# Turning attention probabilities on VectorE, with four row tiles behind them, and another order around the expert search

## The chip, the cores and the metric

The kernel runs on one core of one Trainium2 chip. The time is the device time of one execution in microseconds (us); three executions of the kernel before gave a median of 831.52 (830.76 to 831.57). Engines are TensorE (PE; its weight loads are the rows PEld), VectorE (DVE), ScalarE (ACT), GpSimd (POOL) and the queue engine SyncE (SP), which issues most DMAs.

## The reference, cut to what matters

```
kv = linear_bn(x, kv_w, ...).reshape(64, 196, 12, 32 + 64)      # x: 64 images x 196 positions x 96
q  = linear_bn(x[every 2nd row and column], q_w, ...)           # 64 x 49 x 12 x 32
attn = softmax(einsum('bqhd,bkhd->bhqk', q, k) * 32**-0.5 + attention_biases[:, bias_idxs])
h  = linear_bn(hard_swish(einsum('bhqk,bkhd->bqhd', attn, v).reshape(64, 49, 768)), proj_w, ...)
h  = h + retention(layernorm(h))                                # 64 x 49 x 128, 8 heads of 16
t  = layernorm(h).reshape(3136, 128)
p  = softmax(t @ gate_w);  scores, tok = top_k(p.T, 196)        # 16 experts, 196 tokens each
for e: y = (gelu(t[tok[e]] @ w1[e] + b1[e]) @ w2[e] + b2[e]) * scores[e];  out.at[tok[e]].add(y)
return h + out + gelu(t @ sw1 + sb1) @ sw2 + sb2
```

All arithmetic in the parts named here is fp32.

## The kernel before

The program is written out engine by engine: each engine has its own list of instructions, and semaphores alone order them (`wait_ge` waits, `then_inc` counts up). Nothing reorders a list, so an instruction that waits holds back all that stand behind it on its engine.

**Attention** goes over 32 pairs of images (`NP`), image A = 2i and image B = 2i+1 of pair i. One image has 12 heads x 49 queries = 588 rows of scores over 196 keys, cut into 5 chunks of 118 rows (the last 116). The projections are folded: `q_product` (L1055) makes q of both images, `g_product` (L1069) multiplies it by the key weights, 12 products of 32 rows that lie on three 32-row tiles of the array, and `copy_g` (L727, DVE) puts that into `g_t`. Per image then: `s_product` (L1082) makes the scores straight from `x_t`; `add_bias` (L711, DVE) adds the bias and takes the row extremum; `exps` (L455, ACT) makes exp with its row sum; `row_sums` (L735, DVE) inverts the sums of two chunks at a time; POOL scales the rows (L373); `turn_probs` (L1097, PE) transposes them in ten pieces; `copy_pt` (L721, DVE) copies three groups out of PSUM into `p_t`; `px_product` (L1106) makes probabilities times x, four products of 98 rows by 294 columns; `copy_px` (L467, ACT) copies it in two halves. Once a pair: `o_product` (L1122), 12 products of 64 by 98 in two column tiles; `relu` (L475, ACT) and `hard_swish` (L744, DVE) over 588 columns; `project` (L1113) and `take_h` (L739, DVE) of the pair before. The pairs are software-pipelined: the orders stand in the functions `body` of PE, ACT and DVE. A product of fp32 runs as two passes, so the profile counts two matmuls for each.

**Retention** follows in 8 groups of 4 pairs (`NG`). Its last rounds serve only the second layernorm and the gate's logits (`turn_hn`, `logits`).

**Search, shared expert.** The 196 best tokens of each expert are found by a search of 15 steps on DVE, each with one small PE product for totals (`total`, L1369). Between the totals PE works through the shared expert in 64 pieces (`shared_piece`), three a step; `S1`, `S2`, `S3`, `S4` say how many are done before the sums for ties (L1410), before the slots are transposed, and at the end. POOL adds the residual to each of the 8 groups (`add_residual`, L408), and SP sends them out. DVE then builds token lists for experts 0 to 7 (group 0) and 8 to 15 (group 1) from one-hot numbers (L951 to L991), with `list_product` (L1430) and `pick_slots` (L1438) on PE.

**Experts.** POOL gathers the tokens by indirect DMA (L421) and adds the result to the output by indirect DMA (L429), two each per expert. Four buffers go round (`RING`). PE transposes the tokens (`turn_tok`), and does `hidden` and `output`. Before the loop over the experts, the order of the first of them is written out: turn 0, hidden 0, `list_product(1)`, turn 1, hidden 1, `pick_slots(1)`, turn 2, output 0, hidden 2, turn 3, output 1. POOL gathers three experts, waits until the shared output is in DRAM, gathers the fourth, and scatters expert 0.

Of the kernel before, what the change touches and what calls it, by code (L numbers as in the profile page):

```python
# [12 lines left out]
ALU = mybir.AluOpType  # L13
# [8 lines left out]
C = 96  # L22
# [7 lines left out]
CR = -(-ROWS // CH)  # L30
# [46 lines left out]
def build(nc, d, out):  # L77
    with ExitStack() as ctx:
# [11 lines left out]
        s_bank, t_bank, m_bank = bank[0:3], bank[3:5], bank[5:8]  # L90
# [65 lines left out]
        x_n = [sb(f"x_n{p}", [HALF, 4, CA]) for p in range(2)]  # L156
        q_t = sb("q_t", [QR, HCH, T2])
        g_t = sb("g_t", [CA, 2, ROWS])
        probs = sb("probs", [CR, 2, CH, N])
        neg_max = sb("neg_max", [CR, 2, CH])  # L160
        p_t = sb("p_t", [HALF, 2, ROWS])
        px_t = sb("px_t", [CA, H, T2])
        p_sum = sb("p_sum", [CR, 2, CH])
        p_rec = sb("p_rec", [CR, 2, CH])
        o_u = sb("o_u", [128, 2, 3 * T2])
        three = sb("three", [128, 1])
        a_t = [sb(f"a_t{p}", [128, 2, 3 * T2]) for p in range(2)]
# [87 lines left out]
        t_ready, pt_copied = sem("t_ready"), sem("pt_copied")  # L255
# [11 lines left out]
        with nc.Block() as block:  # L267
            @block.sync
            def _(sp):
# [38 lines left out]
                with sp.Fori(1, NP // 2) as j:  # L308
                    for p in range(2):
# [3 lines left out]
                        sp.wait_ge(o_ready, 2 * i - 2)  # L313
# [28 lines left out]
            def _(pool):  # L342
                for p in range(2):
                    if p:
                        pool.wait_ge(ones_set, 3 * p)
                    nc.gpsimd.memset(x_t[p][C:CA, :], 1.0).then_inc(ones_set, 1)
                    pool.wait_ge(ones_set, 3 * p + 1)
                    nc.gpsimd.memset(x_s[p][C:CA, :], 1.0).then_inc(ones_set, 1)
                    pool.wait_ge(ones_set, 3 * p + 2)
                    nc.gpsimd.memset(x_n[p][:, :, C:CA], 1.0).then_inc(ones_set, 1)  # L350
                pool.wait_ge(ones_set, 6)
                nc.gpsimd.memset(ones[:], 1.0).then_inc(ones_made, 1)

# [12 lines left out]
                def normalise_probs(k, kp):  # L366

                    for t in range(3):
                        pool.wait_ge(rec_done, 3 * k + t + 1)
                        pool.sem_inc(pool_waited, 1)  # L370
                        for c in range(2 * t, min(2 * t + 2, CH)):
                            m = chunk_rows(c)
                            ins = nc.gpsimd.tensor_scalar(probs[0:m, kp, c, :], probs[0:m, kp, c, :], p_rec[0:m, kp, c:c + 1], 0.0,  # L373
# [37 lines left out]
                with pool.Fori(0, NG // 2) as j:  # L411
                    for p in range(2):
                        add_residual(2 * j + p, p)
# [29 lines left out]
            def _(act):  # L443
# [6 lines left out]
                def exps(k, kp, chunks=range(CH)):  # L450

                    for c in chunks:
                        m = chunk_rows(c)
                        act.wait_ge(ttr_done, CH * k + c + 1)
                        nc.scalar.activation(probs[0:m, kp, c, :], probs[0:m, kp, c, :], ACT.Exp,  # L455
# [3 lines left out]
                def copy_q(i):  # L459

                    act.wait_ge(q2_ready, i + 1)
                    nc.scalar.copy(q_t[:], t_bank[1][0:QR, 0:HCH * T2].rearrange("p (c t) -> p c t", c=HCH)).then_inc(q2_copied, 1)
# [1119 lines left out]
```

## Time and profile before

| | us |
|---|---|
| median of 3 runs | 831.52 |
| the profiled execution | 831.37 |
| its span | 829.6 |
| PE busy | 719.4 (87%) |
| DVE busy | 467.0 (56%) |
| ACT busy | 361.2 (44%) |
| POOL busy | 270.5 (33%) |

Busy is the time in which an engine has an instruction under way. A matmul's duration in the trace includes its way through the array, so consecutive ones overlap, and what one costs is read from start to start. The granted clock is the share of TensorE's 2.4 GHz: 1.00, or 0.50 for 1.2 GHz.

### The profile page before, as it was taken

What the parts mean: (1) busy time and instruction counts of PE and PEld (TensorE: products, weight loads), DVE (VectorE), ACT (ScalarE), POOL (GpSimd) and SP (SyncE); (2) the same over time, 40 slices, a digit from 0 to 9 for tenths busy, and PEclk for the clock granted to TensorE, in tenths of its full rate; (3) what the DMA queues carried; (4) which work ended last, traced back from release to release, by engine and by line L of the source; (5) the groups of instructions that cost most, each with busy time, mean ns of one, the idle gap of its engine ahead of it and who ended that gap; (6) DMA issues with size and microseconds to landing.
All of it is one profiled execution on the core that took longest, in us unless ns stands there. A gap on an engine that the chain in (4) does not pass through costs nothing.

```text
span 829.6 us, 22108 instructions
## 1 busy us (share of the span) xinstructions
PE 719.4 (87%) x7494; PEld 593.8 (72%) x7494; DVE 467.0 (56%) x1867; ACT 361.2 (44%) x1103; POOL 270.5 (33%) x457
## 2 busy tenths in 40 slices
PE   5999999999999999999999967989856995676671
PEld 5978888888888888888888744666644775676561
DVE  6575757576666676666666654575545869011110
ACT  0355555555555555555554425564413331132220
POOL 2133333333332323232323200231311114377774
PEclk9999999999999999999999979797956998688986
DMA  8511100010001010101010000000004201055531
GB/s 215 119 33 25 26 24 25 24 25 24 25 18 31 16 33 16 33 16 33 16 26 23 8 1 2 3 4 2 3 0 139 85 26 31 25 139 119 126 78 17
DMA packets 45323, 33.86 MB, mean 41 GB/s; under 512 B 23744, under 2 KB 39535, under 8 KB 45277
## 3 DMA queue, kind: packets, MB, share of 16 engines
q1 hardware_dynamic: 40156, 29.80, 13.5%
q0 software_dynamic: 5120, 3.42, 3.0%
q8 instruction: 32, 0.52, 0.3%
q14 instruction: 15, 0.12, 0.0%
HBM read 28.18 MB, written 5.02 MB: 40 GB/s over the span
## 4 chain that ended last, share of the span: by engine, by line
PE 72%; DVE 11%; POOL 5%; DMA 4%; issue 4%; ACT 3%; SPq 0%; POOLq 0%; DVEq 0%
PE psum L1106 16%; PE psum L1082 13%; PE psum L1097 8%; PE psum L1113 5%; PE psum L1122 5%; PE psum L1069 3%; POOL out_dram L429 3%; PE psum L1055 3%; DMA out_dram<-y,idx_all 2%; PE psum L1457 2%; PE psum L1382 2%; PE psum L1468 2%; PE psum L1374 2%; PE psum L1283 1%; PE psum L1307 1%
## 5 line engine op out<-in xcount | busy, mean ns | idle before, releaser
L373 POOL TENSOR_SCALAR probs<-probs,p_rec 118x196 f32<-118x196 f32 (+1 forms) x320 | 133.3, 429 | 326.0 <-DVE p_rec L735 326.0
L455 ACT ACTIVATE probs<-probs,neg_max 118x196 f32<-118x196 f32 (+1 forms) x320 | 143.5, 449 | 83.3 <-DVE neg_max L711 83.3
L1106 PE MATMUL psum<-p_t,x_n 98*97 98x294 f32 x512 | 141.7, 419 | 2.8 <-issue 1.7
L1082 PE MATMUL psum<-x_t,g_t 97*118 97x196 f32 (+1 forms) x640 | 123.7, 333 | 0.0
L721 DVE COPY p_t<-psum 98x472 f32<-98x472 f32 (+1 forms) x192 | 102.4, 561 | 30.1 <-PE psum L1097 28.2
L711 DVE CUSTOM_DVE_ANT_0 probs<-psum,bias_neg 118x196 f32<-118x196 f32 (+1 forms) x320 | 100.0, 358 | 34.3 <-PE psum L1082 33.5
L1106 PEld LDWEIGHTS psum<-p_t,x_n 98*97 98x97 f32 x512 | 81.9, 165 | 43.3 <-issue 10.3
L1082 PEld LDWEIGHTS psum<-x_t,g_t 97*118 97x118 f32 (+1 forms) x640 | 102.9, 183 | 0.1
L1097 PE MATMUL psum<-ident,probs 118*98 118x118 f32 (+1 forms) x640 | 87.5, 267 | 9.0 <-DVE p_t L721 8.6
L467 ACT COPY px_t<-psum 97x294 f32<-97x294 f32 x128 | 52.2, 408 | 80.1 <-PE psum L1106 75.8
L1097 PEld LDWEIGHTS psum<-ident,probs 118*98 118x98 f32 (+1 forms) x640 | 68.4, 128 | 22.3 <-issue 10.0
L735 DVE RECIPROCAL p_rec<-p_sum 118x2 f32<-118x2 f32 (+1 forms) x192 | 30.5, 159 | 58.5 <-ACT probs L455 58.5
L455 ACT ACTIVATION_READ_ACCUMULATOR probs<-probs,neg_max 118x1 f32 (+1 forms) x320 | 60.1, 188 | 0.0
L429 POOL DMA_INDIRECT out_dram<-y,idx_all x32 | 49.5, 1547 | 27.8 <-DVE y L1016 13.7
L727 DVE COPY g_t<-psum 97x392 f32<-97x392 f32 x96 | 51.9, 550 | 2.7 <-PE psum L1069 2.7
L1013 DVE TENSOR_TENSOR y<-psum,b 98x128 f32<-98x128 f32 x32 | 7.8, 286 | 75.2 <-PE psum L1468 59.8
L1113 PE MATMUL psum<-proj,a_t 128*98 128x128 f32 x384 | 49.7, 279 | 0.4 <-DVE h_all L739 0.4
L1113 PEld LDWEIGHTS psum<-proj,a_t 128*98 128x98 f32 x384 | 42.9, 165 | 4.4 <-DVE h_all L739 0.6
L1122 PEld LDWEIGHTS psum<-px_t,v_aug 97*64 97x64 f32 x768 | 34.2, 136 | 14.5 <-ACT px_t L467 13.5
L744 DVE SCALAR_TENSOR_TENSOR a_t<-o_u,psum 128x588 f32<-128x588 f32 x32 | 24.6, 767 | 34.0 <-ACT o_u L475 34.0
L1122 PE MATMUL psum<-px_t,v_aug 97*64 97x98 f32 x768 | 41.4, 256 | 0.0
L1457 PE MATMUL psum<-tok_t,w 128*128 128x196 f32 x128 | 33.4, 419 | 7.1 <-ACT tok_t L620 6.2
(207 smaller groups left out, 1057.4 us busy)
## 6 DMA issues: line engine op xcount, KB each, us to landing
w<-in_w_dram SPq DMA_DIRECT2D x32, 256.0 KB
x_t<-in_x_t_dram SPq DMA_DIRECT2D x32, 147.0 KB, 2.2
x_n<-in_x_dram SPq DMA_DIRECT2D x32, 147.0 KB
idx_b<-in_idx_dram SPq DMA_DIRECT2D x7, 525.2 KB
prob_rows<-rows SPq DMA_DIRECT2D x1, 1764.0 KB
out_dram<-out_g SPq DMA_DIRECT2D x8, 196.0 KB
x_s<-in_x_s_dram SPq DMA_DIRECT2D x32, 36.8 KB, 1.7
b<-in_b_dram SPq DMA_DIRECT2D x16, 49.0 KB
```

The source lines that it names most:

```text
L373: ins = nc.gpsimd.tensor_scalar(probs[0:m, kp, c, :], probs[0:m, kp, c, :], p_rec[0:m, kp, c:c + 1], 0.0, ALU.mult, ALU.add)
L429: nc.gpsimd.indirect_dma_start(out=out, out_offset=bass.IndirectOffsetOnAxis(ap=idx_all[:, e // EG, s, e % EG:e % EG + 1], axis=0), in_=y[ ...
L455: nc.scalar.activation(probs[0:m, kp, c, :], probs[0:m, kp, c, :], ACT.Exp, bias=neg_max[0:m, kp, c:c + 1], scale=-1.0, accum_out=p_sum[0: ...
L467: nc.scalar.copy(px_t[:, a * 6:(a + 1) * 6, b * NQ:(b + 1) * NQ], o[0:CA, 0:6 * NQ].rearrange("p (h q) -> p h q", h=6)).then_inc(px_copied, 1)
L711: ins = nc.vector.tensor_tensor_reduce(out=probs[0:m, kp, c, :], in0=s_bank[c // 2][0:m, (c % 2) * N:(c % 2 + 1) * N], in1=bias_neg[0:m, c ...
L721: nc.vector.tensor_copy(p_t[:, :, 2 * CR * t:2 * CR * t + w], t_bank[(3 * kk + t) % 2][0:HALF, 0:4 * CR].rearrange("p (s r) -> p s r", s=2 ...
L727: nc.vector.tensor_copy(g_t[:, :, 4 * g * NQ:4 * (g + 1) * NQ].rearrange("p b (h q) -> p h b q", h=4), m_bank[g][0:CA, 0:4 * T2].rearrange ...
L1082: ins = nc.tensor.matmul(s_bank[c // 2][0:m, (c % 2) * N:(c % 2 + 1) * N], g_t[:, b, c * CR:c * CR + m], x_t[p][:, b * N:(b + 1) * N], sta ...
L1097: ins = nc.tensor.transpose(t_bank[(f0 + t) % 2][0:HALF, o:o + m], probs[0:m, kp, c, s * HALF:(s + 1) * HALF], ident[0:m, 0:m])
L1106: ins = nc.tensor.matmul(banks[a][0:CA, 0:6 * NQ], x_n[p][:, 2 * b + s, :], p_t[:, s, a * 6 * NQ:(a + 1) * 6 * NQ], start=(s == 0), stop=( ...
L1113: ins = nc.tensor.matmul(m_bank[2][0:T2, 0:D], a_t[p][:, c // 3, (c % 3) * T2:(c % 3 + 1) * T2], proj[:, c, :], start=(c == 0), stop=(c == ...
L1122: ins = nc.tensor.matmul(m_bank[a][lo:lo + VD, (h // 2) * T2:(h // 2 + 1) * T2], v_aug[:, 6 * a + h, :], px_t[:, 6 * a + h, :], start=True ...
```

## The change

The chunks become 128 rows (four of 128, one of 76), padded to 7 x 32 = 224 keys, so that rows and keys fall into blocks of 32 by 32. VectorE's 32 by 32 block transpose turns the probabilities, SBUF to SBUF, in three instructions an image (448, 448 and 224 columns; `turn_probs` is now a DVE function). The ten PE transposes and the three PSUM copies go. The product with x then has 32 keys in each step: 7 steps x 4 row tiles = 28 products an image of 97 output rows by 160 columns (128 on the fourth tile), each row tile with its own PSUM bank. For this x is loaded in an arrangement padded by the host with its column of ones, once for each of the four groups of 32 partitions, so four DMAs of 174 KB a pair stand for one of 147 KB. `copy_px` is one ACT copy of 640 columns over four banks. The middle third of `g_t` is copied by ACT (`copy_g_mid`). `o_product`, `relu` and `hard_swish` work per image, on 49 and 294 columns, and all three `body` orders are new. POOL clears the padding at the start.

Around the search, four pieces of the shared expert move into the end of retention, and `S1` to `S3` change; with the renumbering, 47 pieces stand before the sums for ties where 53 did, and 9 where 7 did behind the slots. POOL gathers four experts and only then adds the last two residuals. On PE, `list_product(1)` stands ahead of the first tokens, and `output(0)` ahead of `hidden(1)`.

Of the diff, the new functions and orders (lines taken away are left out where the text above tells of them; indentation is cut by eight):

```diff
-            sp.dma_start(x_n[p][:, :, 0:C],
-                         d["x"][ds(i * 2, 2)].rearrange("b (s p) c -> p (b s) c", s=2)).then_inc(xn_in[p], 16)
+            for r in range(RB):
+                sp.dma_start(x_b[p][SQ * r:SQ * (r + 1)], d["x_b"][ds(i, 1)].rearrange("i a b j c -> (i a) b j c")).then_inc(xn_in[p], 16)
...
-        for e in range(RING - 1):
+        for e in range(RING):
             gather(e)
+        for p in range(2):
+            add_residual(NG - 2 + p, p)
         for p in range(2):
             pool.wait_ge(out_sent[p], 16 * NG // 2)
         for e in range(E):
-            if e + RING - 1 < E:
+            if e >= 1 and e + RING - 1 < E:
...
+        def copy_g_mid(i, o=s_bank[1]):
+            act.wait_ge(g_ready, i + 1)
+            nc.scalar.copy(g_t[:, :, 4 * NQ:8 * NQ].rearrange("p b (h q) -> p h b q", h=4),
+                           o[0:CA, 0:4 * T2].rearrange("p (h b q) -> p h b q", h=4, b=2)).then_inc(g_mid, 1)
+        def copy_px(k, b):
+            act.wait_ge(px_ready, k + 1)
+            nc.scalar.copy(px_t[:, b, :].rearrange("p (c r x) -> p c r x", c=CH, r=RB),
+                           psum[0:CA, 3:3 + RB, 0:CH * SQ].rearrange("p r (c x) -> p c r x", c=CH)).then_inc(px_copied, 1)
...
         def body(i, first=False, last=False):
+            exps(2 * i + 1, 1, range(0, 2))
+            if not first:
+                relu(2 * i - 1)
+            exps(2 * i + 1, 1, range(2, 3))
             if not last:
                 copy_q(i + 1)
+            exps(2 * i + 1, 1, range(3, CH))
+            copy_px(2 * i, 0)
             if not last:
+                copy_g_mid(i + 1)
+                exps(2 * i + 2, 0, range(0, 1))
+            relu(2 * i, first)
             if not last:
+                exps(2 * i + 2, 0, range(1, 2))
+            copy_px(2 * i + 1, 1)
             if not last:
+                exps(2 * i + 2, 0, range(2, CH))
...
+        def turn_probs(k, b, t, first=False):
+            dve.wait_ge(norm_done, 3 * k + t + 1)
+            if not first and t == 0:
+                dve.wait_ge(px_ready, k - 1)
+            m = CR if t < 2 else LAST * SQ
+            n = min(2 * t + 2, CH)
+            nc.vector.transpose(p_t[b][0:m, 2 * t:n, :].rearrange("p c k -> p (c k)"),
+                                probs[0:m, b, 2 * t:n, :].rearrange("p c k -> p (c k)")).then_inc(pt_ready, 1)
...
         def body(i, p, first=False, last=False):
+            add_bias(2 * i + 1, 1, first=first, chunks=range(0, 2))
+            row_sums(2 * i, 0, 1)
+            turn_probs(2 * i, 0, 0, first=first)
+            add_bias(2 * i + 1, 1, chunks=range(2, 4))
+            row_sums(2 * i, 0, 2)
+            turn_probs(2 * i, 0, 1)
+            add_bias(2 * i + 1, 1, chunks=range(4, 5))
+            if not first:
+                hard_swish(2 * i - 1, 1 - p, 1)
             row_sums(2 * i + 1, 1, 0)
+            turn_probs(2 * i, 0, 2)
+            row_sums(2 * i + 1, 1, 1)
+            row_sums(2 * i + 1, 1, 2)
             if not last:
                 copy_g(i + 1, 0)
                 copy_g(i + 1, 2)
             if not first:
                 take_h(i - 1)
+            for t in range(3):
+                turn_probs(2 * i + 1, 1, t, first=first)
+            if not last:
+                add_bias(2 * i + 2, 0)
+            hard_swish(2 * i, p, 0)
+            if not last:
+                row_sums(2 * i + 2, 0, 0)
...
+        def px_product(k, b, p, i, first=False):
+            pe.wait_ge(pt_ready, 3 * k + 3)
+            if b == 0:
+                pe.wait_ge(xn_in[p], loaded(i, p, RB))
+            if not first:
+                pe.wait_ge(px_copied, k)
+            for j in range(KS):
+                for r in range(RB):
+                    n = CH if r < LAST else CH - 1
+                    ins = nc.tensor.matmul(px_bank[r][0:CA, 0:n * SQ], x_b[p][SQ * r:SQ * (r + 1), b, j, :],
+                                           p_t[b][SQ * r:SQ * (r + 1), 0:n, j * SQ:(j + 1) * SQ], start=(j == 0), stop=(j == KS - 1))
+            ins.then_inc(px_ready, 1)
...
+        def o_product(k, b):
+            pe.wait_ge(px_copied, k + 1)
+            for h in range(H):
                 lo = VD * (h % 2)
+                ins = nc.tensor.matmul(o_bank[lo:lo + VD, (h // 2) * NQ:(h // 2 + 1) * NQ], v_aug[:, h, :], px_t[:, b, h * NQ:(h + 1) * NQ],
                                        start=True, stop=True)
             ins.then_inc(o_ready, 1)
...
         def body(i, p, first=False, last=False):
+            s_product(2 * i + 1, 1, p)
+            if not first:
+                pe.wait_ge(a_ready, 2 * i - 1)
+                o_product(2 * i - 1, 1)
             if not last:
+                q_product(i + 1, 1 - p)
+            px_product(2 * i, 0, p, i, first=first)
             if not last:
+                g_product(i + 1)
             if not first:
                 project(i - 1, 1 - p)
+            if not last:
+                s_product(2 * i + 2, 0, 1 - p, i + 1)
+            if not first:
+                pe.wait_ge(h_copied, i)
+            o_product(2 * i, 0)
+            px_product(2 * i + 1, 1, p, i)
...
+            if i == NG + 1:
+                shared_hidden(0, 0)
+                shared_hidden(0, 1)
...
+        shared_hidden(0, 2)
+        shared_hidden(0, 3)
...
-        S1, S2, S3, S4 = PIECES * STEPS, PIECES * STEPS + 8, PIECES * STEPS + 12, 2 * HC * NG
+        S1, S2, S3, S4 = PIECES * STEPS, PIECES * STEPS + 2, PIECES * STEPS + 6, 2 * HC * NG - HC
...
+        list_product(1)
         turn_tok(0, 0)
         hidden(0, 0, first=True)
-        list_product(1)
+        pick_slots(1)
         turn_tok(1, 1)
+        output(0, 0, first=True)
         hidden(1, 1)
-        pick_slots(1)
         turn_tok(2, 2)
-        output(0, 0, first=True)
+        output(1, 1)
         hidden(2, 2)
         turn_tok(3, 3)
```

## Rows read from the trace of the kernel before

**Rows 1.** Windows, one pair: engine busy (count), granted clock, DMA.
```profile
303.49:317.48 13.99, 13.94 (x126) 11.58 (x124) 9.19 (x37) 7.50 (x26) 4.17 (x10) 1.00 0.10 24
```

**Rows 2.** Timeline, TensorE, that pair: start, duration, engine, line, operation.
```profile
303.49 1.55 PE L1113 MATMUL psum<-proj,a_t 128*98 128x128 f32 x12
...
304.88 0.84 PE L1055 MATMUL psum<-x_s,wq_t 97*96 97x98 f32 x8
...
305.56 1.84 PE L1082 MATMUL psum<-x_t,g_t 97*118 97x196 f32 x10
...
307.24 0.97 PE L1097 MATMUL psum<-ident,probs 118*98 118x118 f32 x8
...
308.14 0.94 PE L1069 MATMUL psum<-q_t,k_aug 32*97 32x98 f32 x24
...
309.01 0.40 PE L1097 MATMUL psum<-ident,probs 116*98 116x116 f32 x2
...
314.18 2.15 PE L1106 MATMUL psum<-p_t,x_n 98*97 98x294 f32 x8
...
316.26 1.29 PE L1122 MATMUL psum<-px_t,v_aug 97*64 97x98 f32 x24
...
317.48 0.79 PE L1113 MATMUL psum<-proj,a_t 128*98 128x128 f32 x5
```

**Rows 3.** Timeline, VectorE, the same pair.
```profile
302.27 0.17 DVE L735 RECIPROCAL p_rec<-p_sum 118x2 f32<-118x2 f32 x1 [1.04 <-ACT probs L455]
...
307.26 0.36 DVE L711 CUSTOM_DVE_ANT_0 probs<-psum,bias_neg 118x196 f32<-118x196 f32 x1
...
307.55 0.36 DVE L711 CUSTOM_DVE_ANT_0 probs<-psum,bias_neg 118x196 f32<-118x196 f32 x1
```

**Rows 4.** Groups by line and shape: busy, mean ns, idle before.
```profile
L455 ACT ACTIVATE probs<-probs,neg_max 118x196 f32<-118x196 f32 x256 | 114.7, 449 | 83.3 <-DVE neg_max L711 83.3
...
L721 DVE COPY p_t<-psum 98x472 f32<-98x472 f32 x128 | 77.0, 643 | 27.8 <-PE psum L1097 27.8
...
L467 ACT COPY px_t<-psum 97x294 f32<-97x294 f32 x128 | 52.2, 408 | 80.1 <-PE psum L1106 75.8
...
L721 DVE COPY p_t<-psum 98x232 f32<-98x232 f32 x64 | 25.4, 397 | 2.2 <-PE psum L1097 0.3
...
L475 ACT ACTIVATE o_u<-psum,three 128x588 f32<-128x588 f32 x32 | 24.0, 752 | 12.7 <-PE psum L1122 12.7
```

**Rows 5.** Timeline, end of the search to the first expert.
```profile
678.31 0.95 DVE L939 TENSOR_TENSOR_SCAN scan_e<-equal 128x392 f32<-128x392 f32 x1
...
681.84 0.28 PE L1410 MATMUL psum<-col,same_expert 128*128 128x1 f32 x2
...
689.59 7.94 POOL L408 TENSOR_TENSOR out_g<-out_g,h_all 98x512 f32<-98x512 f32 x2 [6.17 <-ACT out_g L610]
...
694.26 1.74 DVE L954 TENSOR_SCALAR part<-slot 98x256 int32<-98x256 int32 x1
...
704.42 1.87 POOL L421 DMA_INDIRECT tok<-prob_rows,idx_all  x1 [6.89 <-DVE idx_all L991]
...
709.13 0.59 PE L1448 MATMUL psum<-ident,tok 98*128 98x98 f32 x2 [7.69 <-DMA tok<-prob_rows,idx_all]
...
713.11 3.29 PE L1430 MATMUL psum<-hot_b,hot_a 98*13 98x16 f16 x239
...
719.22 2.95 PE L1457 MATMUL psum<-tok_t,w 128*128 128x196 f32 x8 [0.46 <-issue]
...
727.01 1.58 POOL L429 DMA_INDIRECT out_dram<-y,idx_all  x1 [11.79 <-DVE y L1016]
```

**Rows 6.** Windows, retention (first two) and experts.
```profile
514.00:516.00 2.00, 0.21 (x8) 0.21 (x12) 1.83 (x9) 0.84 (x3) 0.00 (x0) 1.00 0.00 0
516.00:518.00 2.00, 2.00 (x38) 1.62 (x31) 1.39 (x4) 1.47 (x4) 0.00 (x0) 0.60 0.00 0
780.00:790.00 10.00, 6.32 (x44) 5.74 (x45) 1.64 (x8) 3.29 (x10) 8.16 (x7) 1.00 0.62 144
```

More of the change, by code:

```diff
@@ L702, in add_bias @@
                 def add_bias(k, kp, first=False, chunks=range(CH)):
-                    if not first and 0 in chunks:
-                        dve.wait_ge(t_ready, 3 * k - 3)
+                    if first and 0 in chunks:
+                        dve.wait_ge(pads_set, 2)
+                    elif 0 in chunks:
+                        dve.wait_ge(pt_ready, 3 * k - 3)
                     for c in chunks:
@@ L745, in hard_swish @@
+                def hard_swish(k, p, b):
+                    dve.wait_ge(u_ready, k + 1)
+                    nc.vector.scalar_tensor_tensor(out=a_t[p][:, :, b * NQ:(b + 1) * NQ], in0=o_u[:].rearrange("p (c q) -> p c q", c=6), scalar=6.0,
+                                                   in1=o_bank[:, 0:6 * NQ].rearrange("p (c q) -> p c q", c=6),
                                                    op0=ALU.min, op1=ALU.mult).then_inc(a_ready, 1)
                 def body(i, p, first=False, last=False):
[L748 to L750 removed]
@@ L761, in body @@
-                    row_sums(2 * i + 1, 1, 2)
-                    if not last:
-                        copy_g(i + 1, 2)
-                    for t in range(2):
-                        copy_pt(2 * i + 1, 1, t)
-                    if not last:
-                        add_bias(2 * i + 2, 0, chunks=range(0, 2))
-                    copy_pt(2 * i + 1, 1, 2)
-                    if not last:
-                        add_bias(2 * i + 2, 0, chunks=range(2, CH))
-                        for t in range(3):
-                            row_sums(2 * i + 2, 0, t)
@@ L823, in _ @@
                 sum_parts(4)
-                for g in range(3):
-                    copy_g(0, g)
+                for g in (0, 2):
+                    copy_g(0, g, m_bank)
                 hot(6)
@@ L1142, in body @@
-                    px_product(2 * i, 0, p, s_bank, before_px0)
-                    turn_probs(2 * i + 1, 1, 3, groups=range(0, 2))
-                    if not last:
-                        pe.wait_ge(g_copied, 3 * (i + 1) + 3)
-                        s_product(2 * i + 2, 0, 1 - p, px_out=4 * i, chunks=range(0, 2))
-                    turn_probs(2 * i + 1, 1, 3, groups=range(2, 3))
-                    if not last:
-                        s_product(2 * i + 2, 0, 1 - p, px_out=4 * i, chunks=range(2, CH))
@@ L1200, in _ @@
                         ins.then_inc(bias_turned, 1)
-                s_product(0, 0, 0, first=True, chunks=range(0, 4))
+                s_product(0, 0, 0, 0, chunks=range(0, 4))
                 pe.wait_ge(bias_dve, 2)
                 pe.wait_ge(bias_act, 1)
-                s_product(0, 0, 0, first=True, chunks=range(4, CH))
+                s_product(0, 0, 0, 0, chunks=range(4, CH))
                 pe.wait_ge(weights_copied, 6)
@@ L1494 @@
 WTS2 = 22 * 16
-def chunk_cols(t):
-    return sum(chunk_rows(c) for c in range(2 * t, min(2 * t + 2, CH)))
 def constants():
```

239 lines of the change are left out of this document (86 added, 153 removed).

## The prediction

> **What bounds the kernel now.** I read three views in this order: the windows, to see which engine is full in which stage; the timeline of one pair, for what each step costs; the timeline from the search to the experts. In attention PE is full: in a pair of 13.99 us it is busy 13.94, DVE 9.19, ACT 7.50, POOL 4.17, at clock 1.00 [rows 1]. From start to start [rows 2] the first s_product costs 1.68, the first eight transpose passes .90, g_product .87, a px_product 2.08, o_product 1.22, project 1.39 and q_product .68. 32 such pairs are over half of the time, so the question is whether another engine's order takes over when PE's work shrinks. Behind attention the bound alternates between DVE and PE (search, lists), and from the first scatter at 727.01 to the end POOL issues almost without a break [rows 5, 6].
>
> **The change, part by part: PE's work.** Removed are 20 transpose passes a pair, (.90 / 8) x 20 = 2.25 us [rows 2]. What replaces the px products is not in the trace; its nearest row is g_product, 32-row products on three row tiles. Its 24 passes of 98 columns take .87 with the change of tiling, and .70 from the first start to the last (.94 less .24 for one pass, which is what the q row gives: .84 less 7 x .085), so .70 / 23 = 30 ns each [rows 2]. One pass alone streams its columns at the rate that the 97-row products show: 2.08 us for 8 passes of 294 columns, less .12 for the change of tiling behind it, gives .245 a pass or .83 ns a column, 82 ns for 98. Three tiles at 82 / 30 = 2.7 work nearly threefold, at some 3 ns a pass over the ideal 27. An image now has 14 passes x (3 x 160 + 128 columns) = 8512 columns, 7.1 us in a single stream. Four tiles in perfect step are bound by those with 160 columns: 14 x .133 = 1.87 us. If a fourth tile adds nothing, 7.1 / 2.7 = 2.63. I take 1.87 plus 56 x .003 = 2.0, nearest to the row of g. The Trainium skill (TensorE: Matmul & The Clock Gate, Part 3, Measured speedup vs the span model) gives 3.07 times for four row tiles, which would be 2.3 us; three tiles here do better than that proportion.
>
> The o product has 24 passes an image of 49 columns. Its row is 1.22 for 24 passes of 98 [rows 2], 1.10 without the change of tiling, 46 ns each where two tiles would ideally give 41. Bounds for 49 columns are half of that, .55, and all of it, 1.10; weight loads of 64 columns remain, so I take .74, and .86 with the change of tiling. PE per pair is then 1.80 (s) + .86 (o) + .80 (q) + 2.0 + .87 (g) + 1.39 + 1.80 (s) + .86 + 2.12 = 12.5 us, against 14.0. By PE alone 1.5 us a pair would go, 46 us in all.
>
> **The change: what waits instead.** Take t = 0 where s_product of image B starts, right behind the px product of the last pair. ACT's order is now copy_px, exp of A's chunks 2, 3, 4, exps of B. The copy has 640 columns over four banks; 294 took .41 and 588 over two banks .75 [rows 4], a slope of 1.17 ns, so .81 (bounds .65 and 1.1). It starts at .10; exp 2 runs .91 to 1.36, exp 3 to 1.81, and with its accumulator's read its sum is there at 1.90. Only then can DVE invert the sums of group 1; POOL scales them by 3.1.
>
> DVE's order from there to px_product(A): the inverse, turn 0, add_bias 2 and 3, the inverse, turn 1, add_bias 4, hard_swish, an inverse, turn 2. Pitches: an add .29 [rows 3]. A copy has .159 fixed plus 1.02 ns a column, from .643 for 472 and .397 for 232 [rows 4], and the next instruction starts .07 before its end, as .36 against .29 shows [rows 3]. No row shows DVE's transpose. The copies out of PSUM are the nearest rows: 448 columns at their rate cost .62, .54 in pitch; the last 224 cost .39 to the end. From below it could be a third less (.36), from above twice (1.1). hard_swish of 294 columns is .39 in pitch, an inverse .07. The sum is .07 + .54 + .58 + .07 + .54 + .29 + .39 + .07 + .39 = 2.94, so turn 2 ends at 4.84 and px_product(A) starts at 4.90. PE has done s, o and q by 3.46: it stands idle 1.4 us in every pair. The DVE microarchitecture page of the Trainium skill (Vector Engine (DVE) Microarchitecture Reference, The reshape front-end and per-opcode configuration) lets a transpose stream one element per cycle and lane; that agrees with the rate I took, and would leave the sum as it is.
>
> From 4.90 PE runs 2.0 (px A), .87 (g), 1.39 (project), 1.80 (s of A'), .86 (o), 2.12 (px B) = 9.04. Three waits on this stretch have cover: copy_g 0 and 2 on DVE and the middle one on ACT end at about 8.6 and 9.1, and s of A' wants them from 9.16; take_h ends at 9.8, o(A) wants it at 10.96; the turns of B end near 11.2, px(B) wants them at 11.8. If DVE's turns cost over .2 us more, the last cover goes too. The pair is 4.90 + 9.04 = 13.94, against 13.99 now: 31 x .05 = 1.6 us less. The loop ACT copy, exps, DVE, PE has taken PE's place as the bound, and the 1.5 us that PE saves go into its new idle time.
>
> The last pair holds DVE's layernorm block in both kernels. With the block ahead of a longer serial chain (turns, px, copy_px, o, relu, hard_swish, project one after the other) I put it 1 us later. The x DMAs (695 KB instead of 147 a pair) move 50 GB/s more beside 24 at a DMA share of .10 [rows 1], issued a whole pair ahead by SP: nothing on the path; queued behind them on SP is only the next pair's x_t, issued as early. POOL's clearing of padding lies under the start's DMAs. Attention in sum: -0.6 us.
>
> **Search and first expert.** (a) The sums for ties start at 681.84 although DVE's scans end at 679.26 [rows 5]; PE is in the shared expert. Six pieces fewer stand ahead, so the product falls under the scans: 2.6 us, and .9 for the four products themselves, 3.5 in all. The four pieces moved lie where PE waits for the layernorm. (b) For group 1 DVE's `part` takes 1.74 while POOL adds residuals for 7.94 [rows 5]; both adds go behind the gathers. That frees some 2.9 us of DVE, but two more pieces stand ahead of the list product, so I count only .7: the first gather is at 700.2 instead of 704.42. (c) Tokens arrive 4.7 us after the first gather (709.13). Then before stood turn and hidden 0 (4.0 us to 713.11), the list product and turn 1 (6.1 to 719.22), hidden 1, pick, turn 2 (about 3.9), and output, y and scatter issue (3.9) to 727.01 [rows 5]. Now the list product runs while the tokens are fetched, ends about 1.1 after their arrival, and hidden 1 is behind output 0: 700.2 + 4.7 + 1.1 + 4.0 + 1.6 + 3.9 = 715.5. POOL has eight gathers (10.4), two adds (under 3) and the store of the output (about 2.5) first: 716.1. The scatter starts near 716.5, 10.5 us earlier, and as POOL then issues a scatter pair and a gather pair per expert at a rate that this doesn't touch, all of it reaches the end. If a later expert's products are late instead, 6 remain; nothing of it can be negative unless the search is disturbed.
>
> **Sum.** The profiled execution took 831.37, .15 below the median shown. 831.4 - .6 - 10.5 = 820.3; I say 820.
>
> **Rivals.** *R1, the loop is shorter than I sum:* copy_px at .65, turns at .45, px at 1.87. The pair becomes 13.4 to 13.5, attention -16: 804. For it: PE's own work is 12.5. Against: nothing in the rows is that short.
> *R2, slower, DVE's turns:* a turn of 448 at .85 instead of .54 in pitch. On the path lie two and a half of them: +.78, and B's turns come .2 too late: +.95 a pair, +29 us, 849. It decides from +.37 a pair, where the 11 us are used up: .15 a turn. For it: no row shows the operation, and it works in blocks. Against: it has one input and the copies' volume.
> *R3, slower, four row tiles:* px at 2.3 to 2.63: +.6 to +1.26 a pair, 839 to 859. For it: 97 outputs go to four banks at once, which nothing does now. Against: three do at 2.7. It decides from .19 an image.
> *R4, the clock:* PE idle 1.4 to 1.9 us in each pair beside row-tiled work. In retention a stretch of 2 us with PE busy .21 was followed by clock .60 [rows 6]; with the experts PE is busy .63 and the clock stays 1.00 [rows 6]. If every pair lost 1.5 us so, 867.
> *R5, only the tail disappoints:* 826.
>
> **Chances.** Forecast (812 to 829) .42; R1 .15; R2 .16; R3 .13; R4 .07; R5 .07. The range 803 to 845 leaves out about 2 in 10, the ends of R2, R3 and R4; the forecast's own range is 812 to 829. About .2% is what a measurement of this kernel can tell from no change. Faster takes the forecast, R1, R5 and a small part of R2 and R3: .67. Same .06, slower .27.
>
> **What would show it.** PE's stretches without transposes: px from start to start 2.0 (R3: over 2.2); DVE transposes of .62 for 448 (R2: over .8); copy_px .81; an idle stretch of PE ahead of px(A), released by DVE's turn, of 1.4 us and none elsewhere; a pitch of 13.9 to 14.0; clock 1.00 throughout attention (R4); first gather near 700, first scatter near 716. Wrong would be a pitch below 13.6 or above 14.3, and an idle stretch ahead of s of A' or of px(B).

## The result, and the profile after

The changed kernel takes 818.93 us (median; runs of 813.75 to 819.71), the kernel before 831.14 beside it: a ratio of 0.984, 95% interval 0.981 to 0.987. It is faster by 12 us; 820.0 had been forecast. The profiled execution took 818.68, 12.7 less than that of before. The sum came out within 1.1 us, but not its parts: attention gave more than forecast, the tail less.

The page of after: the span, then busy time by engine, then the 40 slices of TensorE, VectorE and the granted clock.

```profile
span 816.9 us, 28306 instructions
...
PE 673.8 (82%) x10694; PEld 585.5 (72%) x10694; DVE 444.7 (54%) x1867; ACT 363.2 (44%) x1103; POOL 264.2 (32%) x457
...
PE   4989898989899898989898957899957997767671
...
DVE  6566666665656565656565742665535788311110
...
PEclk9999999999999999999999979798856999698986
```

TensorE lost 46 us of busy time (719.4 before), and the span only 12.7. Its digits in attention are no longer a row of nines but 8 and 9 by turns. One pair of the middle answers to [rows 1] (windows; columns as there):

```profile
302.78:316.44 13.66, 12.44 (x228) 11.29 (x225) 8.48 (x37) 7.54 (x26) 4.16 (x11) 1.00 0.28 65
```

The pair is 13.66 long with PE busy 12.44. The next is 13.83, and so on by turns: 13.745 on average. TensorE's timeline of that pair answers to [rows 2]:

```profile
302.78 1.93 PE L1105 MATMUL psum<-x_t,g_t 97*128 97x196 f32 x10
...
304.64 0.91 PE L1135 MATMUL psum<-px_t,v_aug 97*64 97x49 f32 x24
...
305.47 0.92 PE L1080 MATMUL psum<-x_s,wq_t 97*96 97x98 f32 x8
...
307.61 2.15 PE L1120 MATMUL psum<-p_t,x_b 32*97 32x160 f32 x56 [1.22 <-DVE p_t L746]
...
309.59 0.86 PE L1091 MATMUL psum<-q_t,k_aug 32*97 32x98 f32 x24
...
310.38 1.55 PE L1127 MATMUL psum<-proj,a_t 128*98 128x128 f32 x12
...
311.77 1.82 PE L1105 MATMUL psum<-x_t,g_t 97*128 97x196 f32 x10
...
313.52 0.91 PE L1135 MATMUL psum<-px_t,v_aug 97*64 97x49 f32 x24
...
314.36 2.15 PE L1120 MATMUL psum<-p_t,x_b 32*97 32x160 f32 x56
...
316.44 1.93 PE L1105 MATMUL psum<-x_t,g_t 97*128 97x196 f32 x10
```

There is one idle stretch, 1.22 ahead of px(A), released by VectorE's turn (1.40 in every other pair). From start to start px(A) costs 1.98 and px(B) 2.08, o .83 and .84, g .79, project 1.39, and s of A' 1.75. What VectorE does in that stretch, against [rows 3]:

```profile
303.90 0.36 DVE L733 CUSTOM_DVE_ANT_0 probs<-psum,bias_neg 128x196 f32<-128x196 f32 x1 [1.91 <-PE psum L1105]
...
304.54 0.17 DVE L760 RECIPROCAL p_rec<-p_sum 128x2 f32<-128x2 f32 x1
...
304.74 0.65 DVE L746 STREAM_TRANSPOSE p_t<-probs 128x448 f32<-128x448 f32 x1
...
305.92 0.62 DVE L746 STREAM_TRANSPOSE p_t<-probs 128x448 f32<-128x448 f32 x1
...
306.73 0.45 DVE L769 SCALAR_TENSOR_TENSOR a_t<-o_u,psum 128x294 f32<-128x294 f32 x1
...
307.18 0.38 DVE L746 STREAM_TRANSPOSE p_t<-probs 96x224 f32<-96x224 f32 x1
```

From the first add of B at 303.90 to turn 2's end at 307.56 VectorE has work without a break, 3.66 us, and px(A) starts .05 later. The groups by line of attention (window 100 to 460) give the two prices that no row of before had:

```profile
L746 DVE STREAM_TRANSPOSE p_t<-probs 128x448 f32<-128x448 f32 x104 | 63.1, 626 | 0.8
...
L482 ACT COPY px_t<-psum 97x640 f32<-97x640 f32 x52 | 36.0, 692 | 83.0 <-PE psum L1120 83.0
```

And POOL's timeline where the experts begin, against [rows 5]:

```profile
696.13 1.89 POOL L428 DMA_INDIRECT tok<-prob_rows,idx_all  x1 [19.55 <-DVE idx_all L1017]
...
706.96 2.50 POOL L415 TENSOR_TENSOR out_g<-out_g,h_all 98x512 f32<-98x512 f32 x2
...
713.22 1.58 POOL L436 DMA_INDIRECT out_dram<-y,idx_all  x1 [3.76 <-DMA out_dram<-out_g]
...
721.67 1.57 POOL L436 DMA_INDIRECT out_dram<-y,idx_all  x1 [2.40 <-DMA out_dram<-y,idx_all]
```

**Where the 12.7 us of the two spans are.** The first row of the layernorm behind attention starts at 493.05 (497.93 before): -4.9. From there to the second scan of the search nothing changed (180.32 against 180.38). From that scan to the first gather it is 22.76 (26.11 before): -3.4. From the first gather to the first scatter 17.09 (22.59): -5.5. From the first scatter to the end of the span +1.1. The 4.9 of attention are made up as follows: px(A) of pair 2 is 1.6 later (1.5 of it already at the first px product, 45.51 against 44.05), the 28 pairs behind it take 386.27 instead of 393.07 (-6.8), and from there to the layernorm it is .3 more.

**A clock drop.** The windows of after have in the middle pairs one place where the granted clock fell (columns: length, engines, clock, DMA share, GB/s):

```profile
180.00:182.00 2.00, 0.92 (x12) 0.75 (x8) 2.00 (x11) 2.00 (x9) 0.72 (x3) 1.00 0.83 189
182.00:184.00 2.00, 1.68 (x37) 1.71 (x39) 0.38 (x3) 0.46 (x3) 2.00 (x5) 0.74 0.11 38
184.00:186.00 2.00, 2.00 (x36) 2.00 (x33) 0.00 (x0) 0.14 (x1) 0.02 (x1) 0.50 0.00 0
186.00:188.00 2.00, 2.00 (x32) 1.90 (x29) 1.04 (x2) 1.04 (x2) 0.00 (x0) 0.90 0.00 0
```

It fell to .50, TensorE's lower level of 1.2 GHz, behind an idle stretch of 1.40, and this pair was 15.32 long, where the others that begin behind 1.40 take 13.66: 1.7 us. Before, no window of the middle pairs is under 1.00.

### The profile page after: what moved, and what is told of

The parts are those of the page before. It is cut to its first block, busy times and chain, and to the rows that moved or that the text cites. A ratio compares the mean times of both kernels' runs of the same rounds, so it can differ in the third digit from the quotient of the medians.

```text
span 816.9 us, 28306 instructions
## 1 busy us (share of the span) xinstructions
PE 673.8 (82%) x10694; PEld 585.5 (72%) x10694; DVE 444.7 (54%) x1867; ACT 363.2 (44%) x1103; POOL 264.2 (32%) x457
## 4 chain that ended last, share of the span: by engine, by line
PE 55%; DVE 21%; issue 8%; POOL 6%; DMA 4%; ACT 3%; DVEq 1%; SPq 1%; POOLq 0%; ACTq 0%
PE psum L1120 17%; PE psum L1105 10%; PE psum L1127 6%; DVE probs L733 5%; DVE p_t L746 3%; PE psum L1135 3%; POOL out_dram L436 3%; PE psum L1091 3%; PE psum L1338 2%; DMA idx_b<-in_idx_dram 2%; DVE a_t L769 1%; PE psum L1470 1%; PE psum L1280 1%; POOL tok L428 1%; PE psum L1304 1%
## 5 line engine op out<-in xcount | busy, mean ns | idle before, releaser
L380 POOL TENSOR_SCALAR probs<-probs,p_rec 128x196 f32<-128x196 f32 (+1 forms) x320 | 132.3, 428 | 317.4 <-DVE p_rec L760 317.4
L464 ACT ACTIVATE probs<-probs,neg_max 128x196 f32<-128x196 f32 (+1 forms) x320 | 143.3, 451 | 100.0 <-DVE neg_max L733 100.0
L1120 PE MATMUL psum<-p_t,x_b 32*97 32x160 f32 (+1 forms) x3584 | 140.9, 300 | 48.5 <-DVE p_t L746 48.5
L1120 PEld LDWEIGHTS psum<-p_t,x_b 32*97 32x97 f32 x3584 | 123.9, 161 | 55.2 <-DVE p_t L746 32.0
L733 DVE CUSTOM_DVE_ANT_0 probs<-psum,bias_neg 128x196 f32<-128x196 f32 (+1 forms) x320 | 97.0, 345 | 59.6 <-PE psum L1105 58.9
L1105 PE MATMUL psum<-x_t,g_t 97*128 97x196 f32 (+1 forms) x640 | 122.6, 340 | 0.7 <-DVE g_t L752 0.7
L1105 PEld LDWEIGHTS psum<-x_t,g_t 97*128 97x128 f32 (+1 forms) x640 | 102.9, 185 | 8.3 <-issue 6.1
L746 DVE STREAM_TRANSPOSE p_t<-probs 128x448 f32<-128x448 f32 (+1 forms) x192 | 99.1, 542 | 0.9
L464 ACT ACTIVATION_READ_ACCUMULATOR probs<-probs,neg_max 128x1 f32 (+1 forms) x320 | 60.9, 190 | 0.0
L1135 PE MATMUL psum<-px_t,v_aug 97*64 97x49 f32 x1536 | 58.0, 225 | 1.3 <-ACT px_t L482 0.9
```

Source lines behind the costliest of these rows:

```text
L380: ins = nc.gpsimd.tensor_scalar(probs[0:m, kp, c, 0:N], probs[0:m, kp, c, 0:N], p_rec[0:m, kp, c:c + 1], 0.0, ALU.mult, ALU.add)
L464: nc.scalar.activation(probs[0:m, kp, c, 0:N], probs[0:m, kp, c, 0:N], ACT.Exp, bias=neg_max[0:m, kp, c:c + 1], scale=-1.0, accum_out=p_su ...
L733: ins = nc.vector.tensor_tensor_reduce(out=probs[0:m, kp, c, 0:N], in0=s_bank[c // 2][0:m, (c % 2) * N:(c % 2 + 1) * N], in1=bias_neg[0:m, ...
L746: nc.vector.transpose(p_t[b][0:m, 2 * t:n, :].rearrange("p c k -> p (c k)"), probs[0:m, b, 2 * t:n, :].rearrange("p c k -> p (c k)")).then ...
L1105: ins = nc.tensor.matmul(s_bank[c // 2][0:m, (c % 2) * N:(c % 2 + 1) * N], g_t[:, b, c * CR:c * CR + m], x_t[p][:, b * N:(b + 1) * N], sta ...
L1120: ins = nc.tensor.matmul(px_bank[r][0:CA, 0:n * SQ], x_b[p][SQ * r:SQ * (r + 1), b, j, :], p_t[b][SQ * r:SQ * (r + 1), 0:n, j * SQ:(j + 1) ...
```

## The experiments

All ratios are to the kernel before, measured beside each run, with their 95% interval.

**The two halves by themselves.** attn_only is the kernel before with every hunk of the diff outside POOL's gathers and adds and TensorE's search, lists and experts; tail_only is it with those alone.

> The kernel before with the change's attention alone; search, lists and first expert keep the old orders. Two traces put the last px product of the middle pairs 5.2 us earlier and the end of attention 4.9 us earlier, after a start that is 1.4 later. Theory A (the pair is 13.80 instead of 14.04, and that is all): 831.1 - 4.9 = 826.2. Theory B (the prediction's term, a pair of 13.94): 830.5. Theory C (attention gained nothing lasting, the end is set by what follows): 831.1. In the trace: pitch of px(A) 13.8, PE idle 1.2 to 1.4 us ahead of px(A).

Measured: 827.0 us, 0.994 (0.991 to 0.997). Its trace has the same pitches (13.84 and 13.66), the idle stretches of 1.22 and 1.40, and two clock drops: one among the middle pairs, and one in the first pair (14.66 instead of 13.00). This is theory A (826.2); B and C lie outside the interval.

> The kernel before with the change's orders around search and first expert alone; attention keeps the transposes on TensorE. Theory A (the two halves add up; what the traces show is search and lists -3.4, first expert -5.5, given back +1.1): 831.1 - 7.8 = 823.3. Theory B (the prediction's -10.5; the giving back belongs to the meeting with the new attention): 820.6. In the trace: first gather 7.5 ahead of the old 704.4 less nothing for attention, so near 701.0; first scatter near 718.1.

Measured: 823.14 us, 0.988 (0.983 to 0.994), theory A; theory B's 820.6 is inside the interval and is not excluded by the time. The trace has the first gather at 701.27 and the first scatter at 718.90. The halves gave -3.6 and -7.5, together -11.1 against -12.2 for both: they add up within what the runs can tell.

**Has TensorE time to spare?** q_twice adds work ahead of the idle stretch, on the kernel after:

```diff
-                    for c in range(HCH):
-                        ins = nc.tensor.matmul(o[0:QR, ...], wq_t[:, c, :], x_s[p][:], ...)
+                    for _ in range(1 if first else 2):
+                        for c in range(HCH):
+                            ins = nc.tensor.matmul(o[0:QR, ...], wq_t[:, c, :], x_s[p][:], ...)
```

> The kernel after, with q_product's four matrix products issued twice (the second time over the same output, same values): .65 us more of TensorE in each of 31 pairs, ahead of its idle stretch of 1.2 to 1.4 us. Theory A (the pair is set by the loop ScalarE copy, exps, VectorE, px product; TensorE has the time): no change, 818.9 within 1.5, the idle stretch shrinks to .6 to .75. Theory B (TensorE bounds the pair and the idle stretch is something that comes with its work): +20, 839. Theory C (A, and the idle stretch is what lets the clock fall now and then): 1.5 to 3 less, clock 1.00 in every window of attention.

Measured: 818.12 us, 0.982 (0.977 to 0.987): the change of nothing that theory A wanted, 20 us away from B. TensorE's timeline:

```profile
306.16 2.15 PE L1121 MATMUL psum<-p_t,x_b 32*97 32x160 f32 x56 [0.54 <-DVE p_t L746]
...
319.99 2.15 PE L1121 MATMUL psum<-p_t,x_b 32*97 32x160 f32 x56 [0.72 <-DVE p_t L746]
```

The added work went into the idle stretch (.54 and .72 are left) and the pitch stayed 13.66 and 13.84. No window of the middle pairs was under clock 1.00; a gain from that (theory C) is too small to be told in the times.

**What is in the loop.** swish_late takes one VectorE instruction, hard_swish, out of the stretch ahead of px(A). The inverse behind it, which the expectation names too, stays ahead of turn 2 in the edit:

```diff
-                    if not first:
-                        hard_swish(2 * i - 1, 1 - p, 1)
                     row_sums(2 * i + 1, 1, 0)
                     turn_probs(2 * i, 0, 2)
+                    if not first:
+                        hard_swish(2 * i - 1, 1 - p, 1)
```

> The kernel after, with VectorE's hard_swish of the previous image B (and the inverse behind it) taken behind turn 2 of A instead of ahead of it. Theory A (VectorE's serial stretch from the first adds of B to turn 2, 3.66 us without a gap in the trace, is what px(A) waits for): .37 to .45 less a pair, 818.9 - 12 = 807, and the idle stretch of TensorE falls from 1.3 to .9. Theory B (turn 2 waits for POOL's norm or for ScalarE's exps, not for VectorE): 819.

Measured: 804.87 us, 0.968 (0.964 to 0.972), theory A. The pitches are 13.47 and 13.28, .37 less, the price of hard_swish from start to start (307.10 less 306.73 in the VectorE rows above). 30 x .37 is 11 of the 14 us; its first px product was also 1.9 us earlier and it had no clock drop in the middle pairs.

exps_early does it for ScalarE's part:

```diff
-                        exps(2 * i + 2, 0, range(1, 2))
+                        exps(2 * i + 2, 0, range(1, CH))
                     copy_px(2 * i + 1, 1)
-                    if not last:
-                        exps(2 * i + 2, 0, range(2, CH))
```

> The kernel after, with ScalarE's order alone changed: the exps of A's chunks 2, 3, 4 ahead of the copy of B's px. It separates ScalarE's part of the loop from VectorE's. Theory A (copy and exps are covered: exp 3 ends at 304.51, and VectorE's adds, which stand ahead of the inverse, end at 304.54): 0 to .1 a pair, 816 to 819. Theory B (the prediction's loop, in which copy_px and exp 3 start VectorE's chain): the copy's .7 leaves the loop, 818.9 - 20 = 799.

Measured: 820.2 us, 0.983 (0.976 to 0.990), runs of 812.88 to 824.06. The time rules out theory B's 799 and says no more; the trace does. Its pitches are 13.65 and 13.46, .19 less a pair, or 5.5 us in all. The profiled execution (824.06) gave them back in the first pair, which took 18.98 at clock .50 instead of 13.0, and in two drops later. So neither theory is right. In the kernel after, the sum of exp 3 is there at 304.51:

```profile
304.32 0.19 ACT L464 ACTIVATION_READ_ACCUMULATOR probs<-probs,neg_max 128x1 f32 x1
```

The first two adds of B, which stand ahead of the inverse and which TensorE's s_product releases 1.12 after its start, end at 304.55, at the same time. In exps_early only the adds are left to wait for:

```profile
305.50 1.93 PE L1103 MATMUL psum<-x_t,g_t 97*128 97x196 f32 x10
...
307.19 0.16 DVE L758 RECIPROCAL p_rec<-p_sum 128x2 f32<-128x2 f32 x1
307.26 0.62 DVE L744 STREAM_TRANSPOSE p_t<-probs 128x448 f32<-128x448 f32 x1
```

The inverse starts 1.69 behind s_product instead of 1.76, and turn 0 1.76 instead of 1.96. So ScalarE's copy and exps cost the pair .19 and not the copy's whole .69.

**Both orders together.** both_early adds to exps_early an order of VectorE in which the turns of A start as soon as POOL has the norms:

```diff
-                    add_bias(2 * i + 1, 1, first=first, chunks=range(0, 2))
                     row_sums(2 * i, 0, 1)
                     turn_probs(2 * i, 0, 0, first=first)
-                    add_bias(2 * i + 1, 1, chunks=range(2, 4))
+                    add_bias(2 * i + 1, 1, first=first, chunks=range(0, 2))
                     row_sums(2 * i, 0, 2)
                     turn_probs(2 * i, 0, 1)
+                    add_bias(2 * i + 1, 1, chunks=range(2, 4))
+                    turn_probs(2 * i, 0, 2)
                     add_bias(2 * i + 1, 1, chunks=range(4, 5))
                     if not first:
                         hard_swish(2 * i - 1, 1 - p, 1)
                     row_sums(2 * i + 1, 1, 0)
-                    turn_probs(2 * i, 0, 2)
```

> The kernel after, with two orders changed. ScalarE takes the exps of A's chunks 2, 3 and 4 ahead of the copy of B's px instead of behind it (it stands idle 1.14 us there). VectorE takes inverse 1 and turn 0 of A ahead of the first adds of B, turn 1 behind add 1, turn 2 behind add 3, and hard_swish behind add 4. No engine does more or less work. Theory A (the loop sets the pair): px(A) follows q at once, the pair is TensorE's own 12.45, -1.3 in each of 30 pairs: 818.9 - 39 = 780. Theory B (TensorE or something in its four row tiles sets the pair): 818.9. Theory C (another wait comes up half way, POOL's norms or the turns of B): between 790 and 805.

Measured: 774.76 us, 0.932 (0.927 to 0.937), 44 us under the kernel after with the same instructions. A pair in the windows:

```profile
287.86:300.23 12.37, 12.37 (x228) 11.28 (x225) 8.54 (x38) 7.62 (x27) 4.13 (x11) 1.00 0.31 71
```

PE is busy in the whole pair, and each of the 29 pairs from the second on is 12.37 long. Together they take 358.7 us instead of 400.1: 41 of the 44 us.

> The kernel with both orders changed (774.8), with q_product's matrix products issued twice, as in the run on the kernel after where the same .65 us a pair cost nothing. Theory A (with the loop out of the way TensorE is the bound of the pair): +.65 x 31 = +20, 795. Theory B (the pair of 12.37 is set elsewhere): 775.

Measured: 795.73 us, 0.956 (0.952 to 0.961), with a pitch of 13.05. This is theory A: the q products that cost nothing in the kernel after cost 21 us here (.68 a pair). Together, q_twice and this run show what bounds each of the two kernels.

**More work in the stretch.** turn_twice puts a further `transpose` of 448 columns on VectorE ahead of turn 0 of A, into a tile of its own.

> The kernel after, with one more transpose of 448 columns on VectorE ahead of turn 0 of A (into a tile that nobody reads). Theory A (VectorE's stretch sets the pair): +.55 to .62 in 31 pairs, 818.9 + 18 = 837, the idle stretch of TensorE grows to 1.9. Theory B (VectorE has slack): 819. Theory C (A, and a longer idle stretch makes the clock fall more often): 1.7 us more for each pair in which it falls, if in all of them 890; the number of windows of attention under clock 1.00 rises above the one of the kernel after.

Measured: 852.5 us, 1.023 (1.016 to 1.030). That is theory A and part of C. The pitches of undisturbed pairs are 14.18 and 14.36, +.525, so 16 us for the turn. The rest is mainly clock: in the profiled execution 10 of 30 pitches are between 15.79 and 16.02, 1.6 to 1.7 longer each, 16 us in all. One of them, TensorE's timeline, and then the windows behind its start (104.93):

```profile
104.93 3.55 PE L1123 MATMUL psum<-p_t,x_b 32*97 32x160 f32 x56 [1.92 <-DVE p_t L749]
```

```profile
104.00:106.00 2.00, 1.07 (x25) 1.10 (x29) 0.82 (x5) 0.63 (x4) 1.42 (x4) 0.88 0.17 46
106.00:108.00 2.00, 2.00 (x36) 2.00 (x32) 0.00 (x0) 0.00 (x0) 0.62 (x2) 0.50 0.00 0
108.00:110.00 2.00, 2.00 (x36) 1.90 (x33) 0.52 (x2) 1.18 (x2) 0.00 (x0) 0.77 0.00 0
```

The px product takes 3.55 instead of 2.15 behind an idle stretch of 1.92. Behind the first pair the traces show, with the idle stretches of two neighbouring pairs: .54 and .72 no drop; .85 and 1.03 none; 1.02 and 1.21 two; 1.22 and 1.40 one (and one in attn_only); 1.74 and 1.92 ten (one of them behind 1.63). The first pair, whose idle stretches differ, says the same: the clock fell there in the five traces with an idle stretch of 1.93 to 2.31 (attn_only, exps_early, both_early_q, norm_split, both_adds_mid), and in none of the nine whose longest was .28 to 1.57.

**The three places where time was still lost.** The four runs that follow stand on both_early. With the pairs at TensorE's own length, the last pair's stretch stands out. First, norm_split cuts VectorE's layernorm block and lays the parts where it stands idle:

```diff
-                body(NP - 2, 0)
-                ...
-                for i in range(-2, 0):
-                    moments(i + 2, mean_var1)
-                    root(i)
-                body(NP - 1, 1, last=True)
+                body(NP - 2, 0, mid=early_moments)
+                body(NP - 1, 1, last=True, mid=early_root)
+                moments(1, mean_var1)
+                root(-1)
                 hard_swish(2 * NP - 1, 1, 1)
```

`mid` is called behind the last `row_sums` of a body; early_moments holds moments(0) and the two memsets, early_root holds root(-2).

> The kernel with both orders changed (774.8), and VectorE's layernorm block of 8.1 us, which stands ahead of the last pair, cut in three: the moments of group 0 into the pair before, behind its last inverse; the root of group 0 at the same place of the last pair; moments and root of group 1 behind the last pair's hard_swish of A. Theory A (the block is what TensorE waits for in the last pair, 7.3 us, and the clock of .50 that follows costs 2.9 more): the idle stretch ahead of px(A) of the last pair goes, 8 to 10 less, 766. Theory B (the block is only the last of several waits there, and POOL's norms or the exps follow right behind it): 770 to 774. Theory C (the block's parts delay what they are put ahead of): over 775.

Measured: 766.39 us, 0.921 (0.918 to 0.925), theory A: 8.4 less. px(A) of the last pair, in both_early and then in norm_split:

```profile
433.98 4.06 PE L1118 MATMUL psum<-p_t,x_b 32*97 32x160 f32 x56 [7.30 <-DVE p_t L744]
```

```profile
428.48 2.15 PE L1126 MATMUL psum<-p_t,x_b 32*97 32x160 f32 x56 [0.54 <-DVE p_t L744]
```

Second, both_adds_mid moves POOL's last two residual adds, and with them the store of the output, two gathers of tokens ahead.

> The kernel with both orders changed (774.8), and POOL's last two residual adds behind the gathers of expert 1 instead of expert 3. In the kernel after, the first scatter waits until 713.2 for the store of the output whose adds end at 709.5, though the expert's result is there at 710.9. Theory A (the store is what the first scatter waits for, and its delay reaches the end): first scatter .3 behind the result, 2.3 less, 772.5. Theory B (the scatters' phase is paced by the landing of scatters and gathers, and what is won at the first is given back at the second, as the 8.45 from the first to the second scatter show against 6.35 before): 774.8.

The edit: `gather(0); gather(1)`, the two adds, `gather(2); gather(3)`. Measured: 773.59 us, 0.929 (0.926 to 0.932), against 774.76 and 0.932 without it. POOL's timeline:

```profile
670.00 1.58 POOL L436 DMA_INDIRECT out_dram<-y,idx_all  x1 [1.45 <-DVE y L1042]
```

The first scatter now waits for the result and not for the store, 14.68 behind the first gather instead of 16.98. Yet the first to the last scatter takes 96.15 here and 94.83 in both_early. In the fourteen traces this stretch lies between 94.5 and 96.8 (95.49 before, 96.58 after), whatever stands ahead of it. The medians differ by 1.2 us, but the intervals overlap: a gain is not shown.

Third, both_x_late holds back the first loads of x_b.

> The kernel with both orders changed (774.8), and SyncE's loads of the key tiles of pairs 0 and 1 (1.39 MB in all, 294 KB before the change) held back until the last piece of the bias indices has landed. Theory A (these loads slow the indices, and with them the first px product, found at 45.5 after and 44.2 before): first px(A) at 44.1 or earlier, 1.4 less, 773.4. Theory B (the start moves by itself by a us or two from run to run; in the traces so far first px(A) lies between 43.6 and 46.8 with the same order of loads): 774.8 within 1.

The edit: `load_xt(1, 1)`, a wait for the last of the index pieces, and only then `load_xn(0, 0)` and `load_xn(1, 1)`. Measured: 775.26 us, 0.930 (0.927 to 0.933), the first px product at 44.66 (44.54 without the edit). The times don't tell the theories apart (773.4 is inside the interval too), but the trace speaks for B: with the loads held back the start came no sooner. In tail_only, with the old loads, it is at 42.96, and in the kernel before at 44.05, so it moves by itself by as much.

> The kernel with both orders changed, with the three edits of the runs beside it together. Expected is the sum of what they give alone: 774.8 - 9 - 2.3 - 1.4 = 762 if each theory A holds; 766 if only the cut block gives anything.

Measured: 764.99 us, 0.919 (0.917 to 0.922), the fastest kernel here, 54 us under the kernel after and 67 under the one before beside it. It is 1.4 under norm_split, which the intervals don't separate.

## Why the prediction was right, point by point

- **The bound moves from TensorE to a loop through VectorE:** right, and shown (q_twice, both_early_q). TensorE's own work was forecast at 12.5 us a pair and is 12.37 (both_early), and the idle stretch at 1.4 us and is 1.22 and 1.40.
- **Where that loop starts:** this step was partly wrong. The prediction starts VectorE's chain with ScalarE's copy and exp 3, and leaves out the two adds of B that stand ahead of the inverse. These start 1.12 behind TensorE's s_product and end together with exp 3. So VectorE's stretch counts in full (swish_late, turn_twice), but ScalarE's part by .19 only (exps_early). That the start was forecast well all the same, at 1.90 against 1.76, is luck: the wait left out ends when the one counted does.
- **Ahead of px(A), 4.90:** 4.83 and 5.01. Here two terms were off and nearly cancelled. The copy took .69 and not .81, and the inverse started at 1.76 and not at 1.90. From there VectorE's chain took 3.02 and not 2.94, mainly because turn 0 starts .20 behind its inverse, not .07; the turns (.57 and .55 against .54) and hard_swish (.37 against .39) came as forecast. In every other pair .18 more lies between turn 2's end and px(A)'s start; what it is stayed open.
- **Behind px(A), 9.04:** 8.83 measured. This is the step that was mis-sized: .08 for g (its first products take .32 behind the transposes of the kernel before, and .24 here, behind px products of 32 rows like its own); .05 for s (1.75, not 1.80), .02 for o, and .06 for the two px products (1.98 and 2.08, not 2.0 and 2.12).
- **The pair, 13.94 against 13.99:** 13.745 against 14.04, both from px(A) to px(A) and averaged over the two lengths that alternate. The saving was forecast at .05 and is .29, because it is a small difference of two large sums, off by .2 (after) and .05 (before, where the pair that was read is the shorter kind). This is why attention gave 4.9 instead of .6, and it would have given some 6.5 without its one clock drop.
- **The px product at four row tiles (rival R3):** 2.0 was forecast and 1.98 to 2.08 measured, against 7.1 us in a single stream by the estimate of the prediction: 3.4 to 3.6 times. The Trainium skill (TensorE: Matmul & The Clock Gate, Part 3, Measured speedup vs the span model) has 3.07 times for four row tiles, at 512 columns. By that figure a px product would take 2.3 us, an estimate, and the pair 14.3, longer than before; the measured figures decide.
- **VectorE's turns (R2):** .626 for 448 columns, .57 from start to start; forecast .62 and .54, estimated from PSUM copies. R2's .85 did not come.
- **R1, a shorter loop (804):** of its three terms the copy came near (.69 against .65), the turns and the px product did not, and the copy counts only in part.
- **The clock (R4):** forecast as 1.00 throughout, and that missed. It does fall, in one pair of after and in ten of turn_twice, at 1.6 to 1.7 us each. R4's price was right, its frequency was not: drops are rare behind idle stretches of 1.2 to 1.4 and common at 1.6 and above.
- **The x loads, 50 GB/s more:** 41 (65 in the pair of after, 24 before). No wait in the pair is put down to them, as forecast.
- **Tail (a), -3.5:** from the start of the second scan to the instruction that takes the sums for ties (`run`) it is 1.35 instead of 5.03: -3.7. But `sel` then took 1.62 instead of .57, beside a residual add of POOL at 675.31, and the way from `run` to the slots was .6 longer in all.
- **Tail (b), -.7:** .3 measured (16.59 from the slots to the first list of tokens, 16.86 before). `part` takes .29 as soon as POOL is quiet, but TensorE's list product starts at 686.52, behind its shared pieces, and has a gap of 1.65 in it, as before (1.82).
- **Tail (c), -6.3:** the experts' products were sooner than forecast (result 14.75 behind the first gather, not 15.3), and the store of the output later: the prediction's count of POOL's eight gathers, adds and store gives 15.9 from the first gather, and it was 17.09. The store took 3.8 from the adds' end at 709.46, not 2.5. -5.5.
- **"All of it reaches the end":** +1.1 here, because the second scatter waited for the landing of the first (8.45 behind it instead of 6.35). With the same orders it is 6.35 in tail_only, 6.97 in both_early and 8.40 in turn_twice, so the loss varies from execution to execution.
- **The start unaffected:** the trace had +1.5; both_x_late, where the loads are held back, started no sooner.
- **The last pair +1:** +.3 from px(A) of the last but one pair to the layernorm.

The forecast of 820 against 818.9 thus holds by two misses of opposite sign: attention 4.3 better than forecast, the tail 2.7 worse. The sign and the mechanism don't depend on it; the nearness does.

## What to carry to other kernels

When an engine that was full loses work, look for the loop that was just beneath it, count its members in issue order, and reorder those before removing more work: here the change of work in attention brought 4 to 5 of the 12 us, and two orders of the same instructions 44 more. A pair of runs with the same added work, once ahead of the idle stretch and once where there is none, tells which engine bounds. Predict the difference of two periods from the terms that change, not from two full sums.

## What the runs showed of the hardware

- A VectorE transpose of 128 x 448 float32 takes .626 us (96 x 224: .374), about what a copy from PSUM takes (98 x 472: .643).
- 56 passes of 32 rows over four row tiles into four banks of PSUM, 8512 columns, take 1.98 to 2.08 us.
- In these traces no drop of the clock behind the first pair stands behind an idle stretch of TensorE of .54 to 1.03 us; with 1.2 to 1.4 us there were one or two in 30 pairs, with 1.6 to 1.9 us ten. Each costs 1.6 to 1.7 us. In the first pair it fell with 1.93 us or more and not with 1.57 or less, and there it can last (exps_early: 6 us). Much of the spread between executions of one kernel may be these drops; that is not shown.
- `sel`, a VectorE operation on two float32 tiles of SBUF (128 x 392), takes .57 us in the two traces where no POOL add runs beside it, and 1.62 in the twelve where one of 98 x 512 starts at about the same time. `above`, with one such tile, takes .62 in both traces, though in that of before its first .5 us (from 676.22) lies beside an add. `part` in [rows 5] takes 1.74 instead of .29 beside two adds, which themselves take 7.94 instead of 2.5.
